# A graph network's edge step: the cutoff moved to ScalarE, one equality for the wide one-hot rows, picks a step ahead

## The edit

It does three things in a picked step. VectorE makes the 4 x 168 one-hot columns by a single equality of two broadcast operands, without the cutoff; the spill steps keep the four instructions with the cutoff. ScalarE multiplies the picked rows by the cutoff, four Identity activations of 128 columns with a scale for each partition, from `p_xg` into a new double buffer `xg_cut`, behind the Ln of the step; VectorE's message reads `xg_cut` in place of `p_xg`. TensorE makes the pick of a step at the end of the step before, and the bank is free again when ScalarE has read it, not when the message is made.

```diff
+        xg_cut = [kept(f"xg_cut{s}", [P, UNIT]) for s in range(2)]
...
+                def cut_x(m, p, u):
+                    b = sorted_steps.index(u)
+                    act.wait_ge(msg_done, ring_freed(m, p, sorted_steps, b, 2))
+                    act.wait_ge(picked, count(m, p, sorted_steps, b))
+                    for t in range(UNIT_TILES):
+                        cols = slice(t * P, (t + 1) * P)
+                        ins = nc.scalar.activation(xg_cut[b % 2][:, cols], p_xg[:, cols], ACT.Identity,
+                                                   scale=slot_cut[:, slot_unit(u), t:t + 1])
+                    ins.then_inc(xg_cut_done, 1)
...
                     for p in range(2):
+                        if is_sorted(0):
+                            cut_x(m, p, 0)
                         for u in range(units):
                             edge_ln(m, p, u + 2)
+                            if u + 1 < units and is_sorted(u + 1):
+                                cut_x(m, p, u + 1)
...
-                    for t in range(UNIT_TILES):
-                        ins = nc.vector.tensor_scalar(
-                            slot_hot[v % 2][:, t, :], node_no[:, :], slot_rel[:, slot_unit(u), t:t + 1],
-                            slot_cut[:, slot_unit(u), t:t + 1], ALU.is_equal, ALU.mult)
+                    if is_sorted(u):
+                        ins = nc.vector.tensor_tensor(
+                            slot_hot[v % 2][:, :, :], node_no[:, :].unsqueeze(1).to_broadcast([P, UNIT_TILES, SPAN]),
+                            slot_rel[:, slot_unit(u), :].unsqueeze(2).to_broadcast([P, UNIT_TILES, SPAN]), ALU.is_equal)
+                    else:
+                        for t in range(UNIT_TILES):
+                            ins = nc.vector.tensor_scalar(
+                                slot_hot[v % 2][:, t, :], node_no[:, :], slot_rel[:, slot_unit(u), t:t + 1],
+                                slot_cut[:, slot_unit(u), t:t + 1], ALU.is_equal, ALU.mult)
                     ins.then_inc(hot_done, 1)
...
                     if is_sorted(u):
-                        dve.wait_ge(picked, count(m, p, sorted_steps, sorted_steps.index(u)))
-                        x = p_xg
+                        b = sorted_steps.index(u)
+                        dve.wait_ge(xg_cut_done, count(m, p, sorted_steps, b))
+                        x = xg_cut[b % 2]
...
                 def pick_x(m, p, u):
                     b = sorted_steps.index(u)
-                    pe.wait_ge(msg_done, ring_freed(m, p, sorted_steps, b, 1))
+                    pe.wait_ge(xg_cut_done, count(m, p, sorted_steps, b - 1))
...
                     for p in range(2):
+                        if is_sorted(0):
+                            pick_x(m, p, 0)
                         for u in range(units):
                             lin(m, p, u + 2)
                             edge_w(m, p, u)
                             if u > 0:
                                 scatter(m, p, u - 1)
-                            if is_sorted(u):
-                                pick_x(m, p, u)
+                            if u + 1 < units and is_sorted(u + 1):
+                                pick_x(m, p, u + 1)
```

More of the change, by code:

```diff
@@ L326, in gnn_resnorm @@
         picked = sem("picked")
+        xg_cut_done = sem("xg_cut_done")
         hot_done = sem("hot_done")
@@ L865, in _ @@
             for raised in (lin_done, abs_done, exp_done, ln_done, ssp_done, w_done, w_biased, msg_done, scattered,
-                           picked, hot_done, near_added, win_added):
+                           picked, xg_cut_done, hot_done, near_added, win_added):
                 dve.sem_inc(raised, FREE)
```

## The computation

```python
C = 0.5 * (jnp.cos(edge_length * PI / CUTOFF) + 1.0)
C = C * (edge_length <= CUTOFF) * (edge_length >= 0.0)
h = z
for l in range(L):
    W = ssp(edge_attr @ mlp_w1[l] + mlp_b1[l]) @ mlp_w2[l] + mlp_b2[l]
    W = W * C[:, None]
    xf = h @ conv_w1[l]
    msg = xf[src] * W
    agg = jax.ops.segment_sum(msg, dst, num_segments=N)
    x2 = agg @ conv_w2[l] + conv_b2[l]
    h = h + (ssp(x2) @ lin_w[l] + lin_b[l])
return h
```

## Where the time went without the edit

| | |
|---|---|
| time, median of 3 | 7428.69 us (7428.56 to 7434.95) |
| profiled execution | 7434.33 us, span 7432.5 us |
| mean granted TensorE clock | 0.924 |
| busy, share of the span | TensorE 90%, weight load 68%, VectorE 81%, ScalarE 58%, GpSimd 69% |
| picked steps in the program | 840 |
| busy 6600 to 7300 us | TensorE 683.49, VectorE 607.94, ScalarE 459.74 of 700 us |

### One profiled run, no edit

The page is one execution under the profiler, slowest core; times in us unless marked ns, Lnnn a source line. Parts: engine busy times, 40 slices in busy tenths (PEclk is TensorE's granted clock), DMA queues, the critical chain, the costliest instruction groups (busy, mean ns, idle before and its releaser), DMA issues. The chain is left out here.

```text
span 7432.5 us, 216176 instructions
## 1 busy us (share of the span) xinstructions
PE 6723.6 (90%) x75173; PEld 5081.7 (68%) x75173; DVE 6056.9 (81%) x12747; ACT 4316.6 (58%) x6862; POOL 5157.1 (69%) x5297
## 2 busy tenths in 40 slices
PE   1666789999999999899999899999999999999997
PEld 1333357777777777677777677777777777777775
DVE  5666568888878888788888788888788888888887
ACT  1222246666656666566666566666566666666664
POOL 2666757777667777577777577777577775777773
PEclk5555579999999999999999999999999999999998
DMA  4777755555555555455555455555455555555554
GB/s 132 215 219 222 222 149 156 156 154 155 143 142 156 156 155 154 134 153 155 155 157 154 132 156 154 156 155 153 130 157 156 156 154 141 148 153 156 156 156 139
DMA packets 908057, 1171.79 MB, mean 158 GB/s; under 512 B 240044, under 2 KB 584864, under 8 KB 903080
## 3 DMA queue, kind: packets, MB, share of 16 engines
q1 hardware_dynamic: 702418, 799.83, 34.4%
q0 software_dynamic: 169216, 340.01, 19.8%
q10 hardware_dynamic: 35350, 17.92, 0.9%
HBM read 997.29 MB, written 162.53 MB: 156 GB/s over the span
## 5 line engine op out<-in xcount | busy, mean ns | idle before, releaser
L720 POOL DMA_INDIRECT xg<-xf_rows,src_all x4392 | 4252.1, 968 | 1719.2 <-issue 1332.1
L1342 PEld LDWEIGHTS p_w<-w_sb,ssp 128*128 128x128 f32 x16176 | 2131.9, 192 | 974.9 <-issue 775.4
L784 ACT ACTIVATE x_act<-p_lin 128x512 f32<-128x512 f32 x2024 | 1206.3, 596 | 1842.9 <-PE p_lin L1333 1832.4
L1333 PE MATMUL p_lin<-attr_sb,w_sb 101*128 101x512 f32 x4048 | 2173.0, 618 | 82.2 <-DVE ssp L1077 54.0
L1342 PE MATMUL p_w<-w_sb,ssp 128*128 128x128 f32 x16176 | 2140.5, 275 | 0.0
L788 ACT ACTIVATE x_act<-x_act,half_col 128x512 f32<-128x512 f32 x2024 | 1461.6, 722 | 65.7
L1068 DVE TENSOR_TENSOR w_edge<-p_w,b_all 128x512 f32<-128x512 f32 x2022 | 1377.4, 681 | 115.5 <-PE p_w L1342 103.7
L1077 DVE SCALAR_TENSOR_TENSOR ssp<-p_lin,x_act 128x512 f32<-128x512 f32 x2023 | 1387.8, 686 | 24.4 <-ACT x_act L788 18.8
L1377 PE MATMUL p_win<-slot_hot,msg 128*128 128x168 f32 x7392 | 1242.1, 311 | 92.3 <-DVE msg L1100 81.7
L786 ACT ACTIVATE x_act<-x_act 128x512 f32<-128x512 f32 x2024 | 1276.2, 631 | 64.1
L1377 PEld LDWEIGHTS p_win<-slot_hot,msg 128*128 128x128 f32 x7392 | 1068.6, 190 | 154.3 <-issue 149.2
(11 more groups left out here) (143 smaller groups left out, 2570.3 us busy)
## 6 DMA issues: line engine op xcount, KB each, us to landing
attr_sb<-attr_t SPq DMA_DIRECT2D x1241, 200.0 KB
attr_sb<-slot_attr SPq DMA_DIRECT2D x927, 200.0 KB
pick<-slot_pick SPq DMA_DIRECT2D x844, 125.0 KB
onehot<-near_hot SPq DMA_DIRECT2D x1102, 64.0 KB
xg<-xf_rows,src_all POOLq DMA_INDIRECT x4392
slot_rows<-zeros SPq DMA_DIRECT2D x28, 1144.0 KB, 9.0
back<-slot_rows SPq DMA_DIRECT2D x154, 208.0 KB, 5.8
slot_attr<-turned SPq DMA_DIRECT2D x154, 200.0 KB
```

Of the source, the lines that this page charges most:

```text
L720: nc.gpsimd.indirect_dma_start(out=xg[g % XG_BUFS][:, t * P:(t + 1) * P], out_offset=None, in_=xf_rows[p], in_offset=bass.IndirectOffsetOn ...
L784: nc.scalar.activation(x_act[s][:, :], p_lin[s][:, :], ACT.Abs).then_inc(abs_done, 1)
L1333: nc.tensor.matmul(p_lin[s][:, :], w1[w], attr_sb[j][0:lin_rows, :], start=True, stop=True).then_inc(lin_done, 1)
L1342: mm = nc.tensor.matmul(p_w[s][:, cols], ssp[s][:, cols], w2[p], start=True, stop=True)
```

## On the chip

New time over old: 1.0038, so close to no change.

The changed kernel takes 7458.85 us, median of 6 runs, against 7428.62 us for the kernel before (6 runs): a ratio of 1.0038, interval [1.0027, 1.0048]. It is slower by 30 us.

A forecast was written before the change was run, and what follows sets the result against it. The prediction took TensorE to set the pace with VectorE close behind: three quarters of the 177 us TensorE waited for VectorE, 130 us, off 7428.7 us gives 7300 us, between 7215 and 7395; faster 0.83.

The forecast's parts named there:

- TensorE sets the pace and VectorE runs close behind it.: Where the change acts, 2,000 to 7,000 us: TensorE idles little, most idling ended by VectorE, 138 us in 5,000 us.
- VectorE's saving of 0.41 us a picked step: One-hot rows on VectorE: four instructions of 1.27 us become one equality of about 0.86 us, 344 us over 840 steps.
- The saving lands where TensorE waits for VectorE, about 130 us: TensorE's waits before first product, scatters and near accumulator cap the gain at 177 us; three quarters taken, 130 us.
- the 177 us that TensorE waited for VectorE: TensorE's idling ended by VectorE, 138 us in the window, scaled from 657 to all 840 picked steps; caps the gain.
- The scaling falls into ScalarE's idle time: ScalarE's four scalings, 0.6 to 1.2 us a picked step, mostly fall into its 0.91 us idle for the first product.
- The way to a slower kernel that the forecast named: Scaling costs 1.2 us, 0.3 us delaying Abs, Exp and Ln each picked step, 250 us; about 7550 us; slower 0.11.
- Picks a step ahead cost a few us a layer: On TensorE, holding a layer's first pick ahead of the next products costs a few us a layer; TensorE's work unchanged.

## Review

### Why the prediction was wrong

The forecast was 7300 us, a gain of 130 us; the change made the kernel 30 us slower. The main cause is a queue that the forecast did not look at: **GpSimd's gathers became longer, from 968 to 1024 ns, and began to pace the kernel.** They were held up by the VectorE instructions that the change gave two operands in SBUF: the single equality for the one-hot rows, and the message that reads the scaled rows from SBUF. With the scaled rows left in PSUM, and the same work on every engine, the kernel took 7355.8 us instead of 7458.9: this one operand's place costs 103 us. With a quarter of the gathers left out before and after, the change gained 118 us instead of losing 30, so about 148 of the 160 us by which the forecast missed hang on the gathers.

- **"TensorE sets the pace and VectorE runs close behind it."** This is the step that failed: it took the two for the only queues that count, and put a longer gather at nothing. It was right for the kernel before, where leaving out a quarter of the gathers gained only 27 us, but a third queue lay as close. A layer has 788 gathers. From 2000 to 7000 us, with the spill steps' gathers, a gather and the gap behind it took (3578.5 + 1071.8) / 3697 = 1.258 us in the kernel before, 991 us a layer out of 1064, the rest being 49 us of waiting at the change of layer and some 23 us for free buffers. In the changed kernel they took (3759.5 + 1097.4) / 3678 = 1.321 us, 1041 us a layer, and with 25 us at the change of layer and 5 us for buffers that is the layer's 1070 us. The change added 50 us a layer to a queue that had about 42 us to give.
- **VectorE's saving of 0.41 us a picked step.** The size was right: 851 ns for the equality, 0.86 us forecast.
- **The saving lands where TensorE waits for VectorE, about 130 us.** The forecast took three quarters of the 177 us that TensorE waited for VectorE, a share that no row gives. The mechanism was right, and it showed as soon as GpSimd was out of the way: with a quarter of the gathers left out in both kernels, the changed one took 7284.2 us and the one before 7402.7 us, 118 us less. With all gathers the saving turned into VectorE's wait for gathered rows, 174.9 us instead of 34.1 between 2000 and 7000 us.
- **The scaling falls into ScalarE's idle time.** Right. Four scalings of a picked step took 1.14 us, within the 0.6 to 1.2 us forecast, and added to a kernel with the earlier pick they brought it from 7467.2 to 7479.6 us, a difference inside the intervals. The way to a slower kernel that the forecast named, ScalarE delaying Abs, Exp and Ln by 250 us, is therefore not the one that came.
- **Picks a step ahead cost a few us a layer.** The sum behind the 7300 us has no term for this. Alone in the kernel before, the earlier pick took it from 7428.6 to 7467.2 us, 39 us or 6.4 us a layer. The wait at a change of layer is as forecast (3.8 us instead of 0.6), but the new order of TensorE's work was taken to cost nothing else, and the wide scatter's wait for its message grew from 64.1 to 102.5 us between 2000 and 7000 us.

Step by step from the kernel before to the changed one, the parts are: the earlier pick 39 us, the scaling 12 us (not told from nothing), the equality -124 us (from 7479.6 to 7355.8 us, its own hold-up of the gathers included), the message's operand in SBUF 103 us. That they sum to the measured 30 us is no test, since each is the difference of two kernels next to each other in this row. The order matters too: each part was taken with the ones before it in place, so its price in another order is not shown.

### What to carry to other kernels

Before moving an operand from PSUM to SBUF, or joining VectorE instructions into one with two SBUF operands, count what GpSimd does at that time, and how much of a stage its instructions and the fixed gaps between them fill; a busy share of 69% hid a queue that took 991 of 1064 us. An engine that runs ahead of the others shows it by its waits: 49 us at each change of layer while GpSimd was ahead, 25 us when it paced. Where GpSimd paces and a scaled tile can stay in the PSUM bank it came from, leave it there; where GpSimd had time to spare, as with a quarter of the gathers left out, gathers of 1047 ns on average left VectorE's message waiting only 0.4 us for gathered rows in 5000 us.

### What the runs showed of the hardware

- A gather of 128 rows takes 0.94 us on GpSimd with 0.30 us to the next. If it starts inside a VectorE instruction with both tensor operands in SBUF, it is held from 0.12 us after its own start until that instruction ends (1054 of 1054 gathers that started at least 0.065 us into one and 0.14 us before its end): a gather started 0.10 us into an equality of 0.85 us took 1.56 us. If it starts before the instruction or less than 0.045 us into it, it is not held (none of 354). With one operand in PSUM (103 gathers) it took 0.942 us. The mean under the two-operand instructions of the changed kernel, 1.09 to 1.18 us, mixes gathers started early and late in them, and those started before them.
- The same section of the Trainium skill ("SBUF — State Buffer", "Who interferes with whom") reports a probe in which an operation on two tensors did not stall a DMA made by GpSimd, and infers that making descriptors needs only the write side. For an indirect DMA the measurement here differs, 1.18 against 0.94 us under the equality, and it decides. What the gather reads at that moment no run here shows.
- One-hot instructions with a single tensor operand and two scalars for each partition hardly held the gathers: 136 gathers that ran into them in 1000 us took 0.955 us on average, and none more than 1.03 us.
- An equality with both operands broadcast, 672 columns of four-byte numbers, took 851 ns, in line with the 1.04 ns a column of plain sums.
